# A spectral embedding kernel: centring of weights on VectorE, a transposed stationary tile, and another order of an image pair

## The chip, the cores and the metric

One core of one Trainium2 chip. The metric is the device time of the whole program in microseconds: the median of three runs. A profile is of one more execution, whose own time stands beside its span.

## What is computed

64 images of 64x64 pixels go through a Fourier network of 32 channels; its output and an embedding of 77 text tokens per image then pass through attention and a mixture of experts. Only the first part is touched. Cut to what matters:

```
h = layer_norm(x @ fc0_w + fc0_b)
for i in range(4):
    x1 = irfft2(per-mode product of the 24 x 12 low modes of rfft2(h) with w[i])   # 32x32 complex weights a mode
    x2 = einsum('bchw,oc->bohw', h, conv_w[i]) + conv_b[i]
    h  = layer_norm(x1 + x2)          # over the 32 channels, gain and bias
    if i < 3: h = gelu(h)
tokens = gelu(gelu(h @ fc1 + b1) @ fc2 + b2) @ fc3 + b3
```

The mean over output channels that the layer norm would subtract is taken out of the weights beforehand: each row of 32 output channels of `w` has its mean subtracted on the chip ("centring"), and the first of the two halves of each mode is multiplied by a sign column `sgn`.

## The kernel before

The program runs in stages: `stem` (the first layer norm and its transform), then three times `mix` (the product per mode, on TensorE) and a layer pass, then a fourth `mix`, `last_pass`, and the attention part. Work goes by **pairs** of images, 32 pairs `g` a pass; two pairs are a **couple** `i` (`p` = 0 is its even, `p` = 1 its odd pair), and each pair has two halves `h` of two units `u`. Every engine runs its own list of steps in order; `each_step` writes out the first two couples and loops over the rest, with `where(i, p, h, lag)` naming the pair that is so many halves behind. The order is written out by hand in each engine's `even` and `odd` (TensorE: `step(g)` in `layer`); semaphores hold the engines together.

In a layer pass a unit goes this way: TensorE widens the modes into PSUM (`widen`, L530) and adds the pointwise product (`conv`, L547); ScalarE squares (`square`, L903); VectorE sums (`reduce`, L1245, into `var[u]`); GpSimd raises to -0.5 (`rstds`, L1490, into `rstd[u]`); VectorE scales (`normalise`, L1259, which also frees the PSUM bank for the next `widen`), applies gain (L1316) and bias (L1323); ScalarE applies the gelu (L914). TensorE then transposes (`turn`, L594; ScalarE copies the result out in `hc_copy`, L928, and TensorE's next `turn` waits for that copy since all share `t_mid`) and transforms back to modes in two steps: `f1` (L618), a copy by ScalarE (`a_copy`, L944, into `asb`), and the y transform `f2` (L632), whose stationary operand is `asb[:, :, k]`, 32 columns that lie 24 elements apart. The coefficients of the next pair come from DRAM (`gin`), are copied by ScalarE (`coefficients`, L965 and L967), and `i1` (L558) uses them.

The weights of the next `mix` are brought in on the side, one chunk of 9 modes a couple:

- SyncE loads chunk `i` at the head of the couple (`load_w`, L372), once chunk `i-1` is signed (`w_cent`).
- VectorE sums it in the even pair (`w_sum`, L1353), after its second `normalise`.
- GpSimd scales the sums (L1500) and subtracts them (L1502) in the odd pair, between two of the powers.
- ScalarE multiplies the first half by `sgn` in the odd pair (`w_sign`, L974). In the stem GpSimd does that too (L1508).

Of the kernel before, what the change touches and what calls it, by code (L numbers as in the profile page):

```python
# [26 lines left out]
KX, KYH = 12, 12  # L27
# [57 lines left out]
def token_network(nc, t, tokens):  # L85


    with ExitStack() as ctx:
# [21 lines left out]
        asb = sb("asb", [128, C, 2 * KX])  # L110
# [6 lines left out]
        rstd = [sb(f"rstd{u}", [128, 16]) for u in range(2)]  # L117
# [377 lines left out]
        def _(pe):  # L495
# [127 lines left out]
            def f2(s, b, g, m):  # L623
# [4 lines left out]
                for a in range(6):  # L628
                    for c in range(2):
                        for part in range(2):  # L630
                            o, row = KY * (6 * m + a), 64 * c + 32 * part
                            last = nc.tensor.matmul(x_ps[row:row + 32, o:o + KY], asb[:, :, KX * m + 2 * a + c],  # L632
                                                    dy[:, part], start=True, stop=True, tile_position=(0, row))
# [84 lines left out]
            def layer(s):  # L718
# [7 lines left out]
                def step(g):  # L726
# [6 lines left out]
                    if older:  # L733
                        with where_older(g):
                            turn(s, 0, g - 2, 1, 1)
                            f2(s, 0, g - 2, 0)
                    if drain:
                        keep_awake(z_mid[0], 256, 1)
                    if old:
                        turn(s, 0, g - 1, 0, 0)  # L740
                    if older:
                        with where_older(g):
                            f2(s, 0, g - 2, 1)
                    if drain:
                        keep_awake(z_mid[0], 256, 1)
                    if old:
                        turn(s, 0, g - 1, 0, 1)
                    if drain:
                        keep_awake(z_mid[0], 512, 1)

                    if here:
                        widen(s, 0, g, 1)
                        conv(s, 0, g, 1)
                        with where_next(g):
# [133 lines left out]
        def _(act):  # L888
# [52 lines left out]
            def a_copy(s, g, j):  # L941

                act.wait_ge(a_psr, 2 * rank(s, g) + j + 1)
                nc.scalar.copy(asb[:, CH * j:CH * j + CH].rearrange("p c x -> p (c x)"), a_ps).then_inc(a_ready, 1)  # L944
# [24 lines left out]
            def w_sign(s, i):  # L969
# [3 lines left out]
                act.wait_ge(w_sub, 2 * k + 2)  # L973
# [21 lines left out]
            def stem():  # L995
                def step(i, p, h):
# [13 lines left out]
                    if h == 0 and (c := where(i, p, h, 3)):  # L1010
                        xk_copy(c[0])
                each_step(act, step, 3, 2)
# [3 lines left out]
            def layer(s):  # L1016
                def even(i, p):
# [7 lines left out]
                    if old:  # L1025
                        hc_copy(s, old[0], 0, 0)
# [1285 lines left out]
```

## Time and profile before

| | |
|---|---|
| median of three runs | 3182.53 us (3173.91 to 3184.05) |
| profiled execution | 3178.7 us, span 3176.9 us |
| busy share of the span | PE 89%, VectorE (DVE) 66%, ScalarE (ACT) 65%, GpSimd (POOL) 67% |
| granted TensorE clock, mean | 0.959 |
| stem | 0 to 240 us |
| layer passes | 292 to 746, 795 to 1252, 1285 to 1757 us |
| last pass, then attention | to about 2610 us, then to the end |

The engines are read against each other within a stage: each is in order, so its list of steps says what stands behind a wait. The stages before and after the layer passes contain the same instructions in the changed kernel, but for the centring in the stem and some waits. The granted clock of TensorE has two levels, 1.00 (2.4 GHz) and 0.50 (1.2 GHz).

### The profile page before, as it was taken

To read this page: it belongs to the slowest core of one execution; us is meant where nothing else is said; L and a number is where in the kernel's file an instruction comes from. 1 tells how busy PE (TensorE), PEld (TensorE's weight loads), DVE (VectorE), ACT (ScalarE), POOL (GpSimd) and SP (SyncE) were. 2 spreads that over 40 slices of the span, in tenths; PEclk is the share of its full clock that TensorE was granted. 3 is DMA by queue.
4 is the path that set the end of the run, shared out by engine and by line. 5 is a ranking of instruction groups with operands and counts; after the bars stand their busy time and mean duration, and the time that the engine had idled before them with its cause. 6 is when DMAs were issued, how large, how long until landed. Compare 5 with 4: busy or idle time off the path is not lost. (4 is left out here: it accounts for less than half of the span.)

```text
span 3176.9 us, 199484 instructions
## 1 busy us (share of the span) xinstructions
PE 2820.0 (89%) x85132; PEld 1925.4 (61%) x85132; DVE 2086.8 (66%) x3770; ACT 2075.8 (65%) x3500; POOL 2115.6 (67%) x1099
## 2 busy tenths in 40 slices
PE   6886999997899997799999689999999978999997
PEld 4555777775677776577777434444444425766665
DVE  7775888883688885588888344444444436777775
ACT  4663777773577775477776167777777764665664
POOL 3773999993899996599999244544445425666664
PEclk9997999998899999899999789999999998999998
DMA  5764666664466664466665411111112113111110
GB/s 159 229 224 152 180 183 185 183 184 137 142 185 183 179 184 159 135 184 187 182 179 159 132 47 57 58 59 56 59 52 61 50 26 78 31 30 30 30 30 24
DMA packets 237216, 379.88 MB, mean 120 GB/s; under 512 B 117378, under 2 KB 155074, under 8 KB 236818
## 3 DMA queue, kind: packets, MB, share of 16 engines
q1 hardware_dynamic: 225410, 363.99, 38.3%
q10 hardware_dynamic: 7920, 10.03, 1.0%
q0 software_dynamic: 3744, 3.84, 0.9%
q8 instruction: 104, 1.70, 0.2%
q14 instruction: 38, 0.31, 0.0%
HBM read 217.93 MB, written 159.83 MB: 119 GB/s over the span
## 5 line engine op out<-in xcount | busy, mean ns | idle before, releaser
L1490 POOL TENSOR_TENSOR rstd<-var,mhalf 128x16 f32<-128x16 f32 x512 | 1554.9, 3057 | 643.9 <-DVE var L1245 643.1
L1259 DVE TENSOR_TENSOR zt<-ps,rstd 128x512 f32<-128x512 f32 x512 | 345.2, 684 | 81.4 <-POOL rstd L1490 78.6
L547 PEld LDWEIGHTS ps<-cwl,hc 64*64 64x64 f32 x16384 | 273.4, 139 | 203.5 <-issue 203.5
L1245 DVE TENSOR_REDUCE var<-sq 128x16 f32<-128x528 f32 x384 | 267.9, 698 | 189.5 <-ACT sq L903 173.8
L530 PE MATMUL ps<-zb,ex 48*128 48x512 f32 x1024 | 300.8, 662 | 52.5 <-DVE zt L1259 22.9
L594 PE MATMUL ps<-ident,hp 128*128 128x128 f32 x1536 | 277.1, 304 | 46.7 <-ACT ho L928 41.5
L1080 ACT ACTIVATE a<-ps,fc1b 128x1024 f32<-128x1024 f32 x256 | 271.4, 1111 | 64.6 <-PE ps L816 64.6
L547 PE MATMUL ps<-cwl,hc 64*64 64x64 f32 x16384 | 309.2, 226 | 0.0
L558 PEld LDWEIGHTS ps<-dyi,gt 64*48 64x48 f32 x16384 | 215.7, 125 | 140.4 <-issue 140.3
L1316 DVE TENSOR_TENSOR zt<-zt,gbx 128x512 f32<-128x512 f32 x384 | 296.5, 772 | 5.6
L618 PE MATMUL ps<-dx,hp 128*32 128x24 f32 x24576 | 271.9, 193 | 31.4 <-issue 29.0
L903 ACT ACTIVATE sq<-ps 128x512 f32<-128x512 f32 x384 | 230.1, 600 | 87.9 <-PE ps L547 86.0
L618 PEld LDWEIGHTS ps<-dx,hp 128*32 128x32 f32 x24576 | 249.7, 110 | 53.2 <-issue 37.8
L1245 DVE TENSOR_REDUCE var<-sql 128x16 f32<-128x528 f32 x128 | 141.4, 1106 | 209.4 <-ACT sql L903 209.4
L914 ACT ACTIVATE hp<-zt 128x512 f32<-128x512 f32 x384 | 240.3, 629 | 59.0 <-DVE zt L1323 53.4
L1323 DVE TENSOR_TENSOR zt<-zt,gbx 128x512 f32<-128x512 f32 x384 | 264.9, 690 | 6.8
L558 PE MATMUL ps<-dyi,gt 64*48 64x32 f32 x16384 | 237.3, 210 | 29.6 <-ACT gt L967 15.9
L832 PE MATMUL ps<-a,fc 128*64 128x512 f32 x1024 | 253.8, 616 | 3.5 <-ACT a L1080 3.5
L594 PEld LDWEIGHTS ps<-ident,hp 128*128 128x128 f32 x1536 | 204.1, 197 | 72.3 <-ACT ho L928 43.7
L928 ACT COPY ho<-ps 128x512 f32<-128x512 f32 x384 | 226.6, 590 | 12.0 <-PE ps L594 11.4
L2147 POOL TENSOR_TENSOR sm<-sm,mx 128x952 f32<-128x952 f32 x96 | 170.6, 1777 | 91.5 <-DVE mx L2058 91.5
L944 ACT COPY asb<-ps 128x384 f32<-128x384 f32 x192 | 92.0, 479 | 212.7 <-PE ps L618 212.6
(200 smaller groups left out, 4847.5 us busy)
## 6 DMA issues: line engine op xcount, KB each, us to landing
h_scratch<-ho SPq DMA_DIRECT2D x256, 512.0 KB
hc<-h_scratch SPq DMA_DIRECT2D x256, 512.0 KB, 4.4
wsb<-in_w SPq DMA_DIRECT2D x64, 288.0 KB
gin<-g_scratch SPq DMA_DIRECT2D x252, 72.0 KB
gin<-g_scratch SPq DMA_DIRECT2D x504, 36.0 KB
wc<-expert_scratch SPq DMA_DIRECT2D x64, 129.0 KB, 2.6
g_scratch<-hp SPq DMA_DIRECT2D x32, 192.0 KB, 3.9
g_scratch<-hp ACTq DMA_DIRECT2D x32, 192.0 KB, 4.3
```

The source lines that it names most:

```text
L530: nc.tensor.matmul(main_ps(s, h, u), ex[k], zb[b][k, h, :], start=True, stop=False, skip_group_check=True, tile_position=(64 * u, 0))
L547: last = nc.tensor.matmul(main_ps(s, h, u)[64 * m:64 * m + 64, r:512:8], hc[b][k, 8 * h + r, 64 * m:64 * m + 64], cwl[k], start=False, sto ...
L558: last = nc.tensor.matmul(z[c][64 * u:64 * u + 2 * TRIG, 32 * col:32 * col + 32], gt[b][rows, k].rearrange("k n s a -> k (n s a)"), dyi[ro ...
L594: last = nc.tensor.transpose(t_mid[:, 128 * a:128 * a + 128], src, ident[:])
L618: last = nc.tensor.matmul(a_ps[row:row + 32, 2 * KX * k:2 * KX * k + 2 * KX], hp[b][:, u, CH * j + k].rearrange("p v r -> p (v r)"), dx[:, ...
L832: last = nc.tensor.matmul(f2_ps[64 * v:64 * v + 64, u, :], fc2[:], a1[:, 2 * u + v, :], start=True, stop=True, tile_position=(0, 64 * v))
L1080: nc.scalar.activation(a1[:, 2 * u:2 * u + 2, :], f1_ps[:, 2 * u:2 * u + 2, :], ACT.Gelu, bias=fc1b[:]).then_inc(a1_ready, 1)
L1245: nc.vector.tensor_reduce(dst, src, axis=AX.X, op=ALU.add).then_inc(var_ready, 1)
L1259: nc.vector.tensor_tensor(by_px(zt[h][:, u]), by_px(main_ps(s, h, u)), scale, ALU.mult).then_inc(norm_ready, 1)
L1316: nc.vector.tensor_tensor(z, z, channels(s, 0).unsqueeze(2).to_broadcast([128, C, 16]), ALU.mult).then_inc(gain_ready, 1)
L1323: nc.vector.tensor_tensor(z, z, channels(s, 1).unsqueeze(2).to_broadcast([128, C, 16]), ALU.add).then_inc(zt_ready, 1)
L1490: nc.gpsimd.tensor_tensor(rstd[u][:], var[u][:], mhalf[:], ALU.pow).then_inc(rstd_ready, 1)
```

## The change

Four edits at once:

1. **Centring on VectorE.** GpSimd's three instructions go. VectorE's new `w_centre` does scale and subtraction in one `scalar_tensor_tensor`, in the odd pair. `w_sign` stays on ScalarE, now in the stem too. `w_sum` moves to the head of VectorE's even pair, and waits for `w_sub` and no more for the sign.
2. **Stationary columns.** `asb` is laid out `[24, 32]` instead of `[32, 24]`, so that `f2` reads 32 consecutive columns and `a_copy` reads PSUM with a step.
3. **Order.** TensorE: both halves of `f2` together, and the second `turn` behind the second `conv`. ScalarE: a square ahead of the first `hc_copy`, a gelu in the odd pair, `a_copy` of the second half last. VectorE: reductions and norms interleaved in another way.
4. **Four tiles of scales**, `rstd[h][u]`.

```diff
-        asb = sb("asb", [128, C, 2 * KX])
+        asb = sb("asb", [128, 2 * KX, C])
...
-        rstd = [sb(f"rstd{u}", [128, 16]) for u in range(2)]
+        rstd = [[sb(f"rstd{h}{u}", [128, 16]) for u in range(2)] for h in range(2)]
...
-                            last = nc.tensor.matmul(x_ps[row:row + 32, o:o + KY], asb[:, :, KX * m + 2 * a + c],
+                            last = nc.tensor.matmul(x_ps[row:row + 32, o:o + KY], asb[:, KX * m + 2 * a + c],
...
                             turn(s, 0, g - 2, 1, 1)
                             f2(s, 0, g - 2, 0)
+                            f2(s, 0, g - 2, 1)
                     if drain:
-                        keep_awake(z_mid[0], 256, 1)
+                        keep_awake(z_mid[0], 256, 2)
                     if old:
                         turn(s, 0, g - 1, 0, 0)
-                    if older:
-                        with where_older(g):
-                            f2(s, 0, g - 2, 1)
-                    if drain:
-                        keep_awake(z_mid[0], 256, 1)
-                    if old:
-                        turn(s, 0, g - 1, 0, 1)
                     if drain:
                         keep_awake(z_mid[0], 512, 1)
-
                     if here:
                         widen(s, 0, g, 1)
                         conv(s, 0, g, 1)
+                    if old:
+                        turn(s, 0, g - 1, 0, 1)
+                    if here:
                         with where_next(g):
                             i1(s, g + 1, 0, CH)
...
-                nc.scalar.copy(asb[:, CH * j:CH * j + CH].rearrange("p c x -> p (c x)"), a_ps).then_inc(a_ready, 1)
+                nc.scalar.copy(asb[:, :, CH * j:CH * j + CH], a_ps.rearrange("p (c x) -> p x c", c=CH)).then_inc(a_ready, 1)
...
-                act.wait_ge(w_sub, 2 * k + 2)
+                if s is STEM and isinstance(i, int) and i == 0:
+                    act.wait_ge(late_in, NLATE)
+                act.wait_ge(w_sub, k + 1)
...
+                    if p == 1 and h == 1 and behind(i, p, h, 0, 2):
+                        w_sign(STEM, i)
...
-                    if old:
-                        hc_copy(s, old[0], 0, 0)
                     if here:
                         square(s, here[0], 0, 1)
                     if here and nxt:
                         coefficients(s, nxt[0], 1)
                     if old:
-                        gelu(s, old[0], 1, 0)
+                        hc_copy(s, old[0], 0, 0)
                     if older:
                         x_copy(s, older[0])
                     if old:
-                        gelu(s, old[0], 1, 1)
+                        gelu(s, old[0], 1, 0)
...
                     if old:
+                        gelu(s, old[0], 1, 1)
                         hc_copy(s, old[0], 0, 1)
-                        a_copy(s, old[0], 0)
                     if here:
                         square(s, here[0], 1, 1)
+                    if old:
+                        a_copy(s, old[0], 0)
                     if nxt:
                         z_copy(s, nxt[0])
                     if old:
                         hc_copy(s, old[0], 1, 0)
-                        a_copy(s, old[0], 1)
+                    if here:
+                        gelu(s, here[0], 0, 0)
                     if here and p == 1:
                         w_sign(s, i)
                     if here:
-                        gelu(s, here[0], 0, 0)
                         gelu(s, here[0], 0, 1)
+                    if old:
+                        a_copy(s, old[0], 1)
...
-                    dve.wait_ge(w_cent, COUPLES * s + i)
+                    dve.wait_ge(w_sub, COUPLES * s + i)
...
+            def w_centre(s, i):
+
+                chunk = wsb[:, bass.ds(i * WCH, WCH)]
+                dve.wait_ge(w_mean, COUPLES * s + i + 1)
+                nc.vector.scalar_tensor_tensor(chunk, wmean[:].unsqueeze(3).to_broadcast([128, WCH, 2, C]), -1.0 / C, chunk,
+                                               ALU.mult, ALU.add).then_inc(w_sub, 1)
...
+                    if here and p == 0:
+                        w_sum(s, i)
+                    if here and p == 1:
+                        w_centre(s, i)
                     if old:
                         normalise(s, *old, 0)
+                        gain(s, *old, 0)
                     if here:
                         reduce(s, *here, 0)
                     if old:
-                        gain(s, *old, 0)
+                        normalise(s, *old, 1)
                         bias(s, *old, 0)
-                        normalise(s, *old, 1)
-                    if here and p == 0:
-                        w_sum(s, i)
-                    if old:
-                        gain(s, *old, 1)
                     if here:
                         reduce(s, *here, 1)
                     if old:
+                        gain(s, *old, 1)
                         bias(s, *old, 1)
```

VectorE's `odd` gets `z_copy` ahead of the first bias, and its second reduction ahead of the second norm.

VectorE at the head of a couple in the loop of a layer pass, before (`zt1` is the second half of the pair before, `sq0` the first unit of this pair, `wmean<-wsb` the sum of the chunk of weights):

```order
L1259 TENSOR_TENSOR zt1<-ps,rstd0 128x512
L1238 ISA
L48 REGISTER_ALU
L1245 TENSOR_REDUCE var0<-sq0 128x16
L1316 TENSOR_TENSOR zt1<-zt1,gbx 128x512
L1323 TENSOR_TENSOR zt1<-zt1,gbx 128x512
L1249 REGISTER_ALU
L1259 TENSOR_TENSOR zt1<-ps,rstd1 128x512
L1350 ISA
L1353 ISA
L1353 TENSOR_REDUCE wmean<-wsb 128x18
L1316 TENSOR_TENSOR zt1<-zt1,gbx 128x512
```

The same place in the changed kernel:

```order
L1355 ISA
L1355 TENSOR_REDUCE wmean<-wsb 128x18
L1251 ISA
L48 REGISTER_ALU
L1261 TENSOR_TENSOR zt1<-ps,rstd10 128x512
L1318 TENSOR_TENSOR zt1<-zt1,gbx 128x512
L1240 ISA
L48 REGISTER_ALU
L1247 TENSOR_REDUCE var0<-sq0 128x16
L1251 REGISTER_ALU
L1261 TENSOR_TENSOR zt1<-ps,rstd11 128x512
L1325 TENSOR_TENSOR zt1<-zt1,gbx 128x512
```

The sum of the chunk, which waits for its load, has moved from behind five instructions to the head; two norms and a reduction now stand behind it.

ScalarE in the even pair of the changed kernel (`ho0<-ps` is the copy that the `turn` behind the second `conv` waits for; before, it stood between `gt0<-gin` and `sq1<-ps`):

```order
L899 ACTIVATE sq0<-ps 128x16x32
L917 REGISTER_ALU
L924 COPY ho1<-ps 128x512
L958 ISA
L961 COPY gt0<-gin 128x64x6
L899 ACTIVATE sq1<-ps 128x16x32
L963 ACTIVATE gt0<-gin,side 128x64x6
L48 REGISTER_ALU
L917 ISA
L924 COPY ho0<-ps 128x512
```

The copy has moved behind a square and the second copy of the coefficients.

## Rows read from the trace of the kernel before

**Rows 1.** Windows: 330 to 702 us, all engines' busy time, count, clock, DMA
```profile
330.00:702.00 372.00, 352.82 (x16995) 286.30 (x16997) 309.63 (x471) 272.23 (x498) 353.31 (x136) 1.00 0.63 183
```
**Rows 2.** Windows of L1490 alone (GpSimd's powers): stretch, its length, busy time, count, clock, DMA
```profile
330.00:700.00 370.00, 327.73 (x107) 1.00 0.63 183
```
**Rows 3.** Timeline of GpSimd (start, duration, ...): two scalings of sums, three couples apart
```profile
610.44 0.56 POOL L1500 TENSOR_SCALAR wmean<-wmean 128x18 f32<-128x18 f32 x1
...
693.73 0.56 POOL L1500 TENSOR_SCALAR wmean<-wmean 128x18 f32<-128x18 f32 x1
```
**Rows 4.** Timeline of TensorE from the head of a couple, 451 to 466 us
```profile
451.38 1.16 PE L547 MATMUL ps<-cwl,hc 64*64 64x64 f32 x64
...
456.54 0.72 PE L594 MATMUL ps<-ident,hp 128*128 128x128 f32 x4 [0.88 <-ACT ho L928]
457.19 1.13 PE L530 MATMUL ps<-zb,ex 48*128 48x512 f32 x4
...
459.49 1.64 PE L558 MATMUL ps<-dyi,gt 64*48 64x32 f32 x128
...
465.56 0.64 PE L547 MATMUL ps<-cwl,hc 64*64 64x64 f32 x28
```
**Rows 5.** Timeline of ScalarE, 450 to 458 us
```profile
450.50 0.54 ACT L974 ACTIVATE wsb<-wsb,sgn  x1
...
455.14 0.88 ACT L965 COPY gt<-gin 128x384 f32<-128x384 f32 x1 [1.31 <-DMA gin<-g_scratch]
455.92 0.57 ACT L928 COPY ho<-ps 128x512 f32<-128x512 f32 x1
456.40 0.59 ACT L903 ACTIVATE sq<-ps 128x512 f32<-128x512 f32 x1
456.89 0.94 ACT L967 ACTIVATE gt<-gin,side 128x384 f32<-128x384 f32 x1
```
**Rows 6.** Timeline of SyncE's issue of the chunk of weights, same couple
```profile
451.36 0.37 SPq L372 DMA_DIRECT2D wsb<-in_w  x1
```
**Rows 7.** Timeline of VectorE, same couple
```profile
452.06 0.69 DVE L1259 TENSOR_TENSOR zt<-ps,rstd 128x512 f32<-128x512 f32 x1 [0.25 <-POOL rstd L1490]
...
455.96 0.74 DVE L1353 TENSOR_REDUCE wmean<-wsb 128x18 f32 x1
456.62 0.68 DVE L1316 TENSOR_TENSOR zt<-zt,gbx 128x512 f32<-128x512 f32 x1
```
**Rows 8.** Timeline, another couple: SyncE's issue of the chunk
```profile
1070.76 0.37 SPq L372 DMA_DIRECT2D wsb<-in_w  x1
```
**Rows 9.** The same couple, VectorE: the sum that waited for the chunk
```profile
1075.36 0.75 DVE L1353 TENSOR_REDUCE wmean<-wsb 128x18 f32 x1 [0.17 <-DMA wsb<-in_w]
```
**Rows 10.** The same couple, TensorE: a wait, and what ran after it
```profile
1076.16 0.71 PE L594 MATMUL ps<-ident,hp 128*128 128x128 f32 x4 [1.35 <-ACT ho L928]
...
1077.86 1.98 PE L547 MATMUL ps<-cwl,hc 64*64 64x64 f32 x64
1079.60 2.37 PE L558 MATMUL ps<-dyi,gt 64*48 64x32 f32 x128
```
**Rows 11.** TensorE in the last pass behind a longer wait
```profile
1877.85 2.08 PE L530 MATMUL ps<-zb,ex 48*128 48x512 f32 x4 [2.63 <-DVE zt L1259]
```
**Rows 12.** Windows behind the waits of rows 10 and 11 (columns as rows 1)
```profile
1078.00:1081.00 3.00, 3.00 (x136) 3.00 (x139) 1.63 (x3) 1.81 (x4) 2.70 (x1) 0.50 0.00 0
...
1877.00:1883.50 6.50, 5.65 (x72) 2.83 (x74) 1.76 (x3) 1.48 (x3) 0.00 (x0) 0.50 0.07 13
```
**Rows 13.** Weight loads by line: duration in ns, min/median/max
```profile
L632 PEld LDWEIGHTS ps<-dy,asb x9216: 138/164/168, 315.2 to 1756.3; 128*32 128x32 f32 x197
...
L618 PEld LDWEIGHTS ps<-dx,hp x24576: 106/109/159, 301.3 to 1754.0; 128*32 128x32 f32 x200
```
**Rows 14.** Timeline, 444 to 446 us: GpSimd's subtraction and VectorE's gain
```profile
444.58 1.16 POOL L1502 TENSOR_TENSOR wsb<-wsb,wmean 128x576 f32 x1 [0.22 <-POOL wmean L1500]
...
444.86 1.42 DVE L1316 TENSOR_TENSOR zt<-zt,gbx 128x512 f32<-128x512 f32 x1
```

More of the change, by code:

```diff
@@ L1253, in normalise @@
                     by_px = lambda tile: tile.rearrange("p (v c r) -> p v c r", v=2, c=C)
-                    scale = rstd[u][:].rearrange("p (v r) -> p v r", v=2).unsqueeze(2).to_broadcast([128, 2, C, 8])
+                    scale = rstd[h][u][:].rearrange("p (v r) -> p v r", v=2).unsqueeze(2).to_broadcast([128, 2, C, 8])
                 else:
@@ L1257, in normalise @@
                     by_px = lambda tile: tile.rearrange("p (c n) -> p c n", c=C)
-                    scale = rstd[u][:].unsqueeze(1).to_broadcast([128, C, 16])
+                    scale = rstd[h][u][:].unsqueeze(1).to_broadcast([128, C, 16])
                 nc.vector.tensor_tensor(by_px(zt[h][:, u]), by_px(main_ps(s, h, u)), scale, ALU.mult).then_inc(norm_ready, 1)
@@ L1367, in step @@
                         w_sum(STEM, i)
+                    if p == 1 and h == 0 and here:
+                        w_centre(STEM, i)
                 for i in range(2):
@@ L1401, in odd @@
                         reduce(s, *here, 0)
-                    if old:
-                        bias(s, *old, 0)
                     if nxt := where(i, p, 0, -2):
@@ L1406, in odd @@
                     if old:
-                        normalise(s, *old, 1)
+                        bias(s, *old, 0)
                     if here:
@@ L1410, in odd @@
                     if old:
+                        normalise(s, *old, 1)
                         gain(s, *old, 1)
@@ L1488, in rstds, with run_pass @@
                 pool.wait_ge(var_ready, 4 * rank(s, g) + 2 * h + u + 1)
-                nc.gpsimd.tensor_tensor(rstd[u][:], var[u][:], mhalf[:], ALU.pow).then_inc(rstd_ready, 1)
-            def w_centre(s, i):
-                k = COUPLES * s + i
-                chunk = wsb[:, bass.ds(i * WCH, WCH)]
-                if s is STEM and isinstance(i, int) and i == 0:
-                    pool.wait_ge(late_in, NLATE)
-                pool.wait_ge(w_mean, k + 1)
-                waits_apart(pool, passed)
-                nc.gpsimd.tensor_scalar(wmean[:], wmean[:], 1.0 / C, None, ALU.mult).then_inc(w_sub, 1)
-                pool.wait_ge(w_sub, 2 * k + 1)
-                nc.gpsimd.tensor_tensor(chunk, chunk, wmean[:].unsqueeze(3).to_broadcast([128, WCH, 2, C]),
-                                        ALU.subtract).then_inc(w_sub, 1)
-                if s is not STEM:
-                    return
-                pool.wait_ge(w_sub, 2 * k + 2)
-                waits_apart(pool, passed)
-                nc.gpsimd.tensor_tensor(chunk[:, :, 0, :], chunk[:, :, 0, :], sgn[:].unsqueeze(2).to_broadcast([128, WCH, C]),
-                                        ALU.mult).then_inc(w_cent, 1)
-            def run_pass(s, final=False):
+                nc.gpsimd.tensor_tensor(rstd[h][u][:], var[u][:], mhalf[:], ALU.pow).then_inc(rstd_ready, 1)
+            def run_pass(s):
                 def step(i, p, h):
@@ L1515, in step @@
                             rstds(s, 2 * i + p, h, u)
-                            if p == 1 and h == 0 and u == 0 and not final:
-                                w_centre(s, i)
                 each_step(pool, step, 0, 2)
@@ L1524, in stem @@
                     for j in range(4):
-                        if j == 1:
-                            w_centre(STEM, i)
                         if i < 2:
@@ L1552, in _ @@
             nc.gpsimd.tensor_tensor(tstat[:], tstat[:], tmhalf[:], ALU.pow).then_inc(trstd_ready, 1)
-            run_pass(LAYERS, final=True)
+            run_pass(LAYERS)
 BLK = TOK // 3
```

## The prediction

> **What bounds the kernel now.** I read first the windows of each stage, then within the layer passes the timelines of one couple, engine by engine, then the waits that stand in them. The change touches the stem and the three layer passes (292 to 1757 us); the last pass and attention run the same steps.
>
> In a steady stretch of a layer pass [rows 1] TensorE is busy 352.8 of 372 us and GpSimd 353.3; VectorE 309.6 (83%), ScalarE 272.2 (73%). GpSimd's load is the powers: 327.73 us for 107 of them, 3.06 us each [rows 2], eight a couple, and once a couple the centring. Three couples take 693.73 - 610.44 = 83.29 us, so a couple takes 27.76 us [rows 3]. Both TensorE and GpSimd are within some 5% of full, and what decides is whether the in-order lists still meet.
>
> The couple that I follow begins with the first `conv` at E = 451.38 [rows 4]. The reader is to see four times after E. The second `turn` starts at E+5.16, after a wait of 0.88 for ScalarE's copy; the second `widen` starts at E+5.81; `i1` starts at E+8.11; the next pair's first `conv` starts at E+14.18, so the odd pair has 27.76 - 14.18 = 13.58.
>
> **Centring leaves GpSimd.** Its two instructions (0.56 and 1.16 us with a gap, about 1.95 a couple) go [rows 3, 14]. VectorE's gain beside the subtraction took 1.42 instead of 0.68 [rows 7, 14]; that 0.74 goes too. VectorE gets one instruction over 576 elements; no row has it, so I bound it by the gain over 512 (0.68) and the sum over the same 576 (0.74), and take 0.74 because the size is the same. VectorE's busy time stays equal. GpSimd's floor falls from 8 x 3.06 + 1.95 = 26.4 to 24.5 us a couple. That is a gain of up to 1.95 a couple only where GpSimd sets the pace, and below I find that it no longer does: it is covered by a wait of VectorE.
>
> One rule speaks against the move. Rows 14 show the gain held 0.74 us by GpSimd's subtraction; but beside the powers, which fill GpSimd nearly always [rows 1, 2], the gain keeps 0.68 [rows 7]. So I price contention of the new instruction with a power at nothing. The Trainium skill (SBUF — State Buffer, "Who interferes with whom") says that a VectorE instruction with two SBUF inputs and a GpSimd instruction that reads SBUF exclude each other for the whole instruction; by that the centring could wait for a whole power. The rows agree with it for the subtraction and not for the power; the price is among the rivals.
>
> **The sum moves to the head of VectorE's list.** This is the step on which I forecast. The chunk of weights is loaded when the one before is signed: the sign ends at 450.50 + 0.54 = 451.04 [rows 5], SyncE issues at 451.36 [rows 6]. How long until it can be used is seen where the sum waited for it: issued 1070.76, sum started 1075.36, 4.6 us [rows 8, 9]. In my couple too the sum starts 455.96 - 451.36 = 4.6 after the issue [rows 7]. So now the sum meets its data with next to no wait, because five instructions of VectorE stand ahead of it. VectorE itself was free at 452.06 - 0.25 = 451.81, E+0.43 [rows 7].
>
> In the changed order nothing stands ahead, and the load cannot start sooner: the sign stays at the end of the odd pair (a gelu is now ahead of it, a copy of `asb` behind it; taken as equal). So the sum starts at E+4.6 and VectorE stands still for some 4.1 us. Behind it wait the first norm, its gain, the first reduction and the second norm, and TensorE's second `widen` waits for that norm. Five instructions at a spacing of 0.66 (455.96 to 456.62, rows 7), the last counted to its end, are 3.4: norm done at E+8.0, `widen` at E+8.05 instead of E+5.81, **+2.2**. The powers of this half, too, start later, but they then run beside TensorE's later work. A sum 3.2 us after the issue (my low end, a third less than seen) would still give +0.8; with 5.5 us it is +3.1.
>
> **The second `turn` moves behind the second `conv`.** In the even pair it is now behind the late `widen`: 456.54 to 457.19, **+0.65**. In the odd pair, which has no sum, the copy it waits for now stands behind a square and the second copy of the coefficients, and the first waits for its DMA (1.31 us, until E+3.76) [rows 5]. The square costs 0.48 (455.92 to 456.40) and the coefficients 0.84 to 0.94, so the copy ends 1.35 later and the `turn` starts at about E+6.5, `i1` at E+7.15. With the 6.07 from `i1` to the next `conv` [rows 4] the odd pair is 13.2 instead of 13.58, **-0.4**; against this very pair's `i1` at 8.11 it would be -0.95, my other end.
>
> **Consecutive columns.** A load of 32 strided columns takes 164 ns, of 32 consecutive ones 109 [rows 13]. 96 such loads a pair, four column groups side by side, give up to 96 x 0.055 / 4 = 1.3 us a pair; the low end is nothing. I cost it at nothing: in the even pair `f2` stands ahead of the late `widen`, in the odd one ahead of the late `turn`. Without that cover it would be worth up to 96 x 1.3 = 127 us. ScalarE's strided read for `a_copy` I price at nothing too (bounds -0.1 to +0.1 us; its squares read PSUM in steps and take 0.59, rows 5).
>
> **The clock.** TensorE now waits from about E+4 to E+8. Behind a wait of 1.35 us `conv` took 1.98 and `i1` 2.37, and the granted clock was 0.50 (1.2 GHz) [rows 10, 12]; usual are 1.16 and 1.64 [rows 4]. Behind 2.63 us it was 0.50 for a window of 6.5 us [rows 11, 12]. I expect that in each couple. 4.35 us for 2.80 is a factor of 1.55, so 6.5 us at the lower level lose 2.3; about 0.7 of the stretch falls into the wait or into slack ahead of the next norm: **+1.6**. Bounds: nothing, and +3.7 (a lower stretch of some 10 us).
>
> **Sum.** A couple: +2.2 + 0.65 - 0.4 + 1.6 = +4.05, so 31.8 us. 15 couples in each of three passes have their load behind a sign (the first chunk's is early): 45 x 4.05 = +182. The first couples gain about 1 each, -3. Stem: 16 x 0.74 for VectorE's centring against as much contention removed, 0 (-10 to +15). Last pass: only the names of the scale tiles change, 0. That is +180 on the profiled 3178.7, thus 3359; the median of the runs is 3.8 higher, and I predict **3362 us**. With the low ends of the first three and a clock term of 1.5 it is +90, without the clock 45 x (0.8 + 0.65 - 0.95) = +22; with the high ones (+3.1 + 0.65 - 0.4 + 3.0) +285.
>
> **Rivals.** Changes of 0.3% (10 us) are about what a measurement of this kernel can tell.
>
> - *The wait, but a warm clock.* As above without the clock: 45 x (0.5 to 2.45) = +22 to +110, 3204 to 3293. For it: waits of 1.35 us mostly leave the clock alone. Against: the wait is three times that. Chance 0.20.
> - *The wait is absorbed or absent: faster.* VectorE is idle 17%, 4.6 us a couple, which is as much as the stall; or the load comes much sooner. It decides where the second norm is in time for `widen`, for which the sum must start before about E+2.4. Then both pairs are 13.2: 48 x (27.76 - 26.4) = -65, 3117; if ScalarE's late copy hides too, GpSimd's 24.5 sets the pace: 48 x 3.3 = -156, 3026. Against it: rows 8 and 9, 4.6 us for the load, and nothing in the change that starts it sooner. Chance 0.17.
> - *Exclusion by the power.* VectorE's centring waits up to 3.06 us each time: 48 x 3.06 = +147 without my stall, 3330; on top of it the two hardly add up to more than the upper bound. Against: gains of 0.68 beside powers. Chance 0.03. (It is the rule named above.)
> - *Gains and losses cancel*, within 10 us: 0.05. Small slower mixtures: 0.02.
>
> My forecast has 0.53, with 3270 to 3465 as its own range. Slower by over 0.3%: 0.53 + 0.20 + 0.03 + 0.02 = 0.78; same 0.05; faster 0.17. The range leaves out the faster case and a few hundredths above: 3170 to 3470.
>
> **What would show it.** Right: VectorE's sum waits some 4 us for the DMA once a couple; the second `widen` of the even pair waits for a norm; granted clock near 0.8 in the layer passes; couples of about 32 us; powers with idle time ahead. The `turn` behind the second `conv` waits 1 us for ScalarE's copy in odd pairs. Wrong: the sum starts within a microsecond of the previous bias, or the load is issued well ahead of the couple's first `conv`; `f2`'s loads still at 164 ns; the centring well over 0.8 us; a stem that moved by more than 15 us.

## The result and the profile after

| | before | after |
|---|---|---|
| median of the runs, us | 3181.95 | 3317.78 (3313.14 to 3324.99, 4 runs) |
| ratio to before | | 1.0434, 95% interval [1.0404, 1.0464] |
| the profiled execution's own time, us | 3178.7 | 3313.1 |
| its span, us | 3176.9 | 3311.3 |
| mean granted clock | 0.959 | 0.926 |
| a couple in the steady part of the three passes (mean from the third to the last sum of a pass), us | 27.71 / 27.83 / 27.75 | 31.47 / 31.3 / 31.06 |

The changed kernel is 4.3% slower. The time lies in the range of the forecast, 44 us below its value: +136 us where +180 was written.

The window of [rows 1] in the kernel after (TensorE, its weight loads, VectorE, ScalarE, GpSimd with their counts; granted clock; DMA share; GB/s), and below it GpSimd's powers alone, as [rows 2]:

```profile
330.00:702.00 372.00, 312.87 (x14896) 245.41 (x14898) 275.60 (x427) 235.23 (x437) 279.77 (x95) 0.90 0.56 161
...
330.00:700.00 370.00, 277.77 (x95) 0.90 0.56 161
```

TensorE went from 352.8 to 312.9 us busy, GpSimd from 353.3 to 279.8: both engines that were nearly full now stand still, so the time went into a wait and not into work. The waits of the same stretch (us in total, times, longest) name it:

```profile
POOL rstd L1501 <- DVE var L1247: 92.0, 39, 5.6
DVE wmean L1355 <- DMA wsb<-in_w: 61.8, 12, 5.8
PEld ps L530 <- DVE zt L1261: 53.8, 12, 5.0
PE ps L530 <- DVE zt L1261: 51.5, 12, 4.8
```

Twelve couples, twelve waits of VectorE's sum for the chunk of weights, 5.15 us each; twelve waits of TensorE's `widen` for VectorE's normalisation, 4.3 us each; and GpSimd waits for the variances. It is one chain: DMA, sum, norm, `widen`. The couple that stands where the one of [rows 4 to 7] stood, TensorE from its first `conv` (E = 455.21):

```profile
455.21 1.16 PE L547 MATMUL ps<-cwl,hc 64*64 64x64 f32 x64
...
458.00 0.69 PE L594 MATMUL ps<-ident,hp 128*128 128x128 f32 x4
463.34 2.08 PE L530 MATMUL ps<-zb,ex 48*128 48x512 f32 x4 [4.65 <-DVE zt L1261]
465.34 1.98 PE L547 MATMUL ps<-cwl,hc 64*64 64x64 f32 x64
467.26 1.03 PE L594 MATMUL ps<-ident,hp 128*128 128x128 f32 x4
468.22 1.64 PE L558 MATMUL ps<-dyi,gt 64*48 64x32 f32 x128
...
474.27 1.16 PE L547 MATMUL ps<-cwl,hc 64*64 64x64 f32 x64
...
487.03 1.16 PE L547 MATMUL ps<-cwl,hc 64*64 64x64 f32 x64
```

SyncE and then VectorE in the same couple:

```profile
455.48 0.37 SPq L372 DMA_DIRECT2D wsb<-in_w  x1
...
459.99 0.75 DVE L1355 TENSOR_REDUCE wmean<-wsb 128x18 f32 x1 [5.43 <-DMA wsb<-in_w]
460.66 0.68 DVE L1261 TENSOR_TENSOR zt<-ps,rstd 128x512 f32<-128x512 f32 x1
461.38 0.69 DVE L1318 TENSOR_TENSOR zt<-zt,gbx 128x512 f32<-128x512 f32 x1
461.99 0.70 DVE L1247 TENSOR_REDUCE var<-sq 128x16 f32<-128x528 f32 x1
462.60 0.68 DVE L1261 TENSOR_TENSOR zt<-ps,rstd 128x512 f32<-128x512 f32 x1
```

The reader is to see the load issued at 455.48, the sum at 459.99 (4.5 us later, as in [rows 6 to 9]), four instructions behind it, and `widen` at 463.34, E+8.13. The even pair takes 474.27 - 455.21 = 19.06 us, the odd one 12.76. Behind the wait the next three steps of TensorE take about 1.5 to 1.8 times as long (`widen` 2.08 for 1.13, `conv` 1.98 for 1.16, `turn` 1.03 for 0.71), and the granted clock in windows of the same couple goes with it; the last of them holds the return to full speed, at which `i1` takes 1.64 again:

```profile
460.00:463.00 3.00, 0.00 (x0) 0.00 (x0) 2.97 (x5) 2.29 (x5) 0.24 (x1) 0.71 0.59 240
463.00:466.00 3.00, 2.66 (x28) 1.16 (x32) 2.97 (x6) 0.63 (x1) 3.00 (x2) 0.50 0.00 0
466.00:470.00 4.00, 4.00 (x208) 3.60 (x204) 1.94 (x4) 2.09 (x4) 3.68 (x2) 0.74 0.00 0
```

The two other parts did as described. Here are the loads of `f2` (line L632; nothing else in the y transform changed) and the centring on VectorE. The first row gives the busy time in us and the mean in ns, the second min/median/max in ns:

```profile
L632 PEld LDWEIGHTS ps<-dy,asb 128*32 128x32 f32 x9216 | 87.8, 109 | 15.7 <-ACT asb L940 4.4 <-issue 0.3
```

```profile
L1362 DVE SCALAR_TENSOR_TENSOR wsb<-wmean,wsb x64: 749/751/754, 25.2 to 1866.1; 128x576 f32 x53, 128x576 f32<-128x576 f32 x11
```

**Where the 134 us of the spans are.** From the first to the last of the 16 sums of a pass, the three passes take 475.6, 477.9 and 471.7 us, before 424.5, 429.4 and 422.3: +51.1, +48.5, +49.4, together +149. The first sum of the first pass starts earlier, though, and so does the last one of the stem. VectorE after:

```profile
212.95 0.75 DVE L1355 TENSOR_REDUCE wmean<-wsb 128x18 f32 x1
...
266.96 0.75 DVE L1355 TENSOR_REDUCE wmean<-wsb 128x18 f32<-128x576 f32 x1 [3.39 <-DMA wsb<-in_w]
```

and before:

```profile
224.60 0.75 DVE L1353 TENSOR_REDUCE wmean<-wsb 128x18 f32 x1 [0.87 <-DMA wsb<-in_w]
...
281.41 0.74 DVE L1353 TENSOR_REDUCE wmean<-wsb 128x18 f32<-128x576 f32 x1
```

The stem's last sum starts 12 us sooner and the first one of the pass 14. So 149 - 14 = 135 is the difference of the spans, to a microsecond; from the last sum to the end both kernels take 1459 us.

### The profile page after: what moved, and what is told of

Same layout as the page of the kernel before. It is cut to its first block and busy times, and to the rows that moved or that the text cites. A ratio compares the mean times of both kernels' runs of the same rounds, so it can differ in the third digit from the quotient of the medians.

```text
span 3311.3 us, 199145 instructions
## 1 busy us (share of the span) xinstructions
PE 2815.9 (85%) x85132; PEld 1891.7 (57%) x85132; DVE 2094.8 (63%) x3834; ACT 2069.5 (62%) x3516; POOL 1957.3 (59%) x955
## 5 line engine op out<-in xcount | busy, mean ns | idle before, releaser
L1501 POOL TENSOR_TENSOR rstd<-var,mhalf 128x16 f32<-128x16 f32 x512 | 1510.7, 2970 | 932.8 <-DVE var L1247 932.2
L530 PE MATMUL ps<-zb,ex 48*128 48x512 f32 x1024 | 333.4, 729 | 235.3 <-DVE zt L1261 203.9
L547 PEld LDWEIGHTS ps<-cwl,hc 64*64 64x64 f32 x16384 | 304.4, 153 | 229.4 <-issue 229.4
L547 PE MATMUL ps<-cwl,hc 64*64 64x64 f32 x16384 | 342.3, 241 | 0.0
L594 PE MATMUL ps<-ident,hp 128*128 128x128 f32 x1536 | 288.4, 314 | 9.4 <-issue 5.2
L1318 DVE TENSOR_TENSOR zt<-zt,gbx 128x512 f32<-128x512 f32 x384 | 264.8, 690 | 10.3
L1325 DVE TENSOR_TENSOR zt<-zt,gbx 128x512 f32<-128x512 f32 x384 | 263.8, 687 | 6.6
L530 PEld LDWEIGHTS ps<-zb,ex 48*128 48x128 f32 x1024 | 89.0, 206 | 312.6 <-DVE zt L1261 242.6
L558 PE MATMUL ps<-dyi,gt 64*48 64x32 f32 x16384 | 244.8, 213 | 25.8 <-ACT gt L963 17.3
L594 PEld LDWEIGHTS ps<-ident,hp 128*128 128x128 f32 x1536 | 211.1, 198 | 52.7 <-issue 19.1
```

The lines of the kernel that those rows point to most:

```text
L530: nc.tensor.matmul(main_ps(s, h, u), ex[k], zb[b][k, h, :], start=True, stop=False, skip_group_check=True, tile_position=(64 * u, 0))
L547: last = nc.tensor.matmul(main_ps(s, h, u)[64 * m:64 * m + 64, r:512:8], hc[b][k, 8 * h + r, 64 * m:64 * m + 64], cwl[k], start=False, sto ...
L558: last = nc.tensor.matmul(z[c][64 * u:64 * u + 2 * TRIG, 32 * col:32 * col + 32], gt[b][rows, k].rearrange("k n s a -> k (n s a)"), dyi[ro ...
L594: last = nc.tensor.transpose(t_mid[:, 128 * a:128 * a + 128], src, ident[:])
L1318: nc.vector.tensor_tensor(z, z, channels(s, 0).unsqueeze(2).to_broadcast([128, C, 16]), ALU.mult).then_inc(gain_ready, 1)
L1325: nc.vector.tensor_tensor(z, z, channels(s, 1).unsqueeze(2).to_broadcast([128, C, 16]), ALU.add).then_inc(zt_ready, 1)
```

## The experiments

My theory: the sum at the head of VectorE's list, which waits for a load that cannot start sooner, is the loss, and about 1.6 us a couple of it is the lower clock behind the wait. The rivals: centring on VectorE itself, ScalarE's late copy, and the new orders as a whole. Pair lengths below are means over the 12 middle couples of each pass (36 in all), from one `widen` at a pair's head to the next: before 13.86 (even) and 13.89 (odd), after 18.60 and 12.71.

**Undo the sum's place alone.** The changed kernel, `w_sum` back behind the second norm and the first bias.

```diff
-                    if here and p == 0:
-                        w_sum(s, i)
                     if here and p == 1:
                         w_centre(s, i)
 ...
                         bias(s, *old, 0)
+                    if here and p == 0:
+                        w_sum(s, i)
```

> The changed kernel with the sum of the chunk back behind the second norm and first bias of the even pair; all else as changed. Theory (the sum at the head of VectorE's list waits about 5 us for its chunk, TensorE's second widen waits for it, and the clock falls behind that wait): the wait for the chunk falls below 0.5 us, no stretch at the lower clock in the steady couples, a couple takes 26.6 us instead of 30.9, and the time is 3318 - 45 x 4.3 = 3125 us (3090 to 3160), below the kernel before. Rival (the new order as a whole, or centring on VectorE, costs the time): over 3250 us.

Measured: 3118.02 us (3112.85 to 3120.25), ratio 0.9804 [0.978, 0.9828]. The couple is 26.6 us, 200 us less than in the changed kernel, and faster than the kernel before. GpSimd's powers in the windows of [rows 1, 2]:

```profile
330.00:702.00 372.00, 342.31 (x17611) 272.51 (x17611) 327.69 (x506) 276.49 (x520) 362.09 (x114) 1.00 0.64 188
...
330.00:700.00 370.00, 360.09 (x113) 1.00 0.64 189
```

GpSimd is busy 97% of the stretch: now the powers set the pace, and the clock in this stretch is full.

**Add the sum's place alone to the kernel before.**

```diff
                     here, old = where(i, p, 0, 0), where(i, p, 0, 1)
+                    if here and p == 0:
+                        w_sum(s, i)
                     if old:
                         normalise(s, *old, 0)
 ...
                         normalise(s, *old, 1)
-                    if here and p == 0:
-                        w_sum(s, i)
-                    if old:
                         gain(s, *old, 1)
```

> The kernel before with nothing changed but the place of the sum: at the head of VectorE's even pair. Centring stays on GpSimd, the order of TensorE and ScalarE and the layout of asb stay. Theory: the move alone costs 2.2 us of TensorE's wait and 1.6 us of lower clock a couple, 45 x 3.8 = 170: 3350 us (3280 to 3400). Rival (the move hurts only together with the new order): within 30 us of 3182.

Measured: 3357.08 us, ratio 1.0547 [1.0515, 1.0578]; even pairs 18.07 us, odd pairs 13.84. VectorE's sum, and the `widen` that is late for it:

```profile
447.71 0.76 DVE L1353 TENSOR_REDUCE wmean<-wsb 128x18 f32 x1 [3.51 <-DMA wsb<-in_w]
```

```profile
451.65 1.91 PE L530 MATMUL ps<-zb,ex 48*128 48x512 f32 x4 [2.38 <-DVE zt L1259]
```

This one step costs +175 us in the old order and +200 in the new one. In the old order it lengthens the even pair alone (+4.2 us); the odd pair behind the wait keeps its 13.84 us.

**Take the wait's cause away instead.** The changed kernel, sum at the head, but SyncE issues the next chunk's load in the odd pair, once the chunk ahead of it is summed, and no longer once it is signed.

```diff
-                    if p == 0 and h == 0 and behind(i, p, h, 0, 2):
+                    if p == 0 and h == 0 and isinstance(i, int) and i == 0:
                         load_w(s, i)
+                    if p == 1 and h == 0 and behind(i, p, h, 0, 2) and not (isinstance(i, int) and i == COUPLES - 1):
+                        load_w(s, i + 1, summed=True)
 ...
-            def load_w(s, i):
+            def load_w(s, i, summed=False):
-                if not (isinstance(i, int) and i == 0 and isinstance(s, int) and s == 0):
+                if summed:
+                    sp.wait_ge(w_mean, s * COUPLES + i)
+                    waits_apart(sp, passed)
+                elif not (isinstance(i, int) and i == 0 and isinstance(s, int) and s == 0):
                     sp.wait_ge(w_cent, s * COUPLES + i)
```

> The changed kernel with the sum still at the head, but SyncE issues the load of the next chunk in the odd pair of a couple, once the chunk before is summed, so some 20 us ahead of its own sum. Theory (it is the load's lateness, not the place of the sum): no wait for the chunk, as e1_sum_back, 3125 us (3085 to 3160). Rival A (VectorE's load of work at the head delays the norms by itself): at least 30 us slower than e1_sum_back. Rival B (the new order costs): over 3250 us.

Measured: 3116.13 us, ratio 0.9793 [0.9765, 0.9822]. Issue and sum, the latter without a wait in its row:

```profile
448.57 0.37 SPq L375 DMA_DIRECT2D wsb<-in_w  x1
...
461.03 0.75 DVE L1360 TENSOR_REDUCE wmean<-wsb 128x18 f32 x1
```

The sum may stand at the head, if its data is there. Three runs from three sides: the wait for the load is the cause. This run and the first one cannot be told apart, and both beat both kernels of the case.

**Centring alone, on the kernel before.** `w_centre` on VectorE at the head of the odd pair as in the change, with the change's waits; GpSimd's three instructions gone; the stem's sign on ScalarE; the orders, the layout of `asb` and the place of the sum old. The two places in the layer pass:

```diff
+                    if here and p == 1:
+                        w_centre(s, i)
                     if old:
                         normalise(s, *old, 0)
 ...
-                            if p == 1 and h == 0 and u == 0 and not final:
-                                w_centre(s, i)
```

> The kernel before with centring alone moved: w_centre on VectorE in the odd pair, the stem's sign on ScalarE, the sum where it was. Order and layout as before. Theory: GpSimd falls from 97% of a couple to some 90%, and the stem ends 14 us sooner as in the changed kernel; TensorE, whose order is the old one, then sets the pace at about 27 us: 3179 - 14 - 48 x 0.75 = 3129 us (3105 to 3150). Rival A (TensorE set the pace all along): stem only, 3160 to 3170. Rival B (exclusion of VectorE's new instruction by the powers, up to 3 us each): over 3190.

Measured: 3173.35 us (10 runs), ratio 0.9965 [0.9948, 0.9982]. The theory missed, and what came is near rival A: the couples stay at 27.86, 28.35 and 27.88, and what is won is the stem, whose last sum starts at 212.4 instead of 224.6. GpSimd was relieved and waited. The waits of its layer pass show on what:

```profile
DVE var L1249 <- ACT sq L903: 59.1, 65, 2.2
ACT asb L944 <- PE ps L618: 50.8, 40, 1.8
PEld ps L547 <- issue: 40.9, 54, 0.8
POOL rstd L1505 <- DVE var L1249: 37.0, 40, 1.6
```

GpSimd's power waits for VectorE's variance, that for ScalarE's square, and ScalarE stands in a copy that waits for TensorE. So GpSimd's load did not set the old kernel's pace. That this chain from engine to engine did is my reading of the waits.

**Consecutive columns alone, on the kernel before.**

```diff
-        asb = sb("asb", [128, C, 2 * KX])
+        asb = sb("asb", [128, 2 * KX, C])
 ...
-                nc.scalar.copy(asb[:, CH * j:CH * j + CH].rearrange("p c x -> p (c x)"), a_ps).then_inc(a_ready, 1)
+                nc.scalar.copy(asb[:, :, CH * j:CH * j + CH], a_ps.rearrange("p (c x) -> p x c", c=CH)).then_inc(a_ready, 1)
```

> The kernel before with the layout of asb alone changed: f2 reads 32 consecutive columns, a_copy writes and reads in steps. The loads of f2 fall from 164 to 109 ns as in the changed kernel. Theory A (GpSimd's powers and centring, 26.4 us a couple, set the pace before): 3175 to 3190 us. Theory B (TensorE sets part of the pace, up to 1.3 us a pair saved, half of it seen): 3120 to 3165 us.

Measured: 3197.64 us, ratio 1.005 [1.0026, 1.0074]: slower by 0.5% with faster loads, and above what either theory allowed. In the first pass TensorE, done sooner, waits longer for ScalarE's copy ahead of the second `turn`:

```profile
410.04 0.80 PE L594 MATMUL ps<-ident,hp 128*128 128x128 f32 x4 [1.50 <-ACT ho L928]
```

and behind this one the granted clock was 0.50 for 6.8 us. Nine such stretches fall between 330 and 690 us; its couples there are 29.16 us, in the other two passes 27.7 as before.

**Both together, old orders** (the edits of the last two runs).

> e7_before_centring with the consecutive columns of asb too; the order of the pair is the old one. Against e1_sum_back (3118) it tells what the new order is worth. Theory A (GpSimd's powers set the pace in e1_sum_back, 97% busy, so the order gives little): 3110 to 3130. Theory B (the order is what lets TensorE's saved time be used; in e5_before_columns it turned into waits and a lower clock): 3135 to 3170.

Measured: 3180.45 us (10 runs), ratio 0.9998 [0.9975, 1.0022], above the range of either theory, though B is right in kind. The run with the sum put back has the new orders of TensorE, ScalarE and VectorE and the four tiles of scales besides, and takes 3118: together those are worth 62 us, as long as the sum does not wait.

**The new orders with strided columns** (the first run with the old layout of `asb`).

> e1_sum_back with asb laid out as before, so f2 reads strided columns again (164 ns a load). Theory A (TensorE needs 0.85 us more a pair and it is on the path): 3118 + 96 x 0.4 = 3155 us (3140 to 3190). Theory B (the powers set the pace, TensorE has room): 3110 to 3128.

Measured: 3127.28 us, ratio 0.9832 [0.9803, 0.986]; couples 26.64, 26.57 and 26.89. So the columns bring 9 us in the new order, whose powers set the pace either way; the intervals of the two ratios (0.9804 and 0.9832) overlap, so that even these 9 are not certain.

**TensorE's order back, the rest new** (on the early-load version).

```diff
                             turn(s, 0, g - 2, 1, 1)
                             f2(s, 0, g - 2, 0)
+                    if drain:
+                        keep_awake(z_mid[0], 256, 1)
+                    if old:
+                        turn(s, 0, g - 1, 0, 0)
+                    if older:
+                        with where_older(g):
                             f2(s, 0, g - 2, 1)
                     if drain:
-                        keep_awake(z_mid[0], 256, 2)
+                        keep_awake(z_mid[0], 256, 1)
                     if old:
-                        turn(s, 0, g - 1, 0, 0)
+                        turn(s, 0, g - 1, 0, 1)
                     if drain:
                         keep_awake(z_mid[0], 512, 1)
+
                     if here:
                         widen(s, 0, g, 1)
                         conv(s, 0, g, 1)
-                    if old:
-                        turn(s, 0, g - 1, 0, 1)
-                    if here:
```

> The early-load version (3116) with TensorE's own order of a pair as it was before the change (first turn between the two y transforms, second turn ahead of the second widen); ScalarE's and VectorE's orders stay the changed ones. Theory A (the orders pay only together: ScalarE now makes the copy of the first turn behind its second square, and the second turn, which overwrites the same bank, stands ahead of the second widen again, so TensorE waits for it at the head of each second conv): 1 to 2 us a couple slower, 3160 to 3210, with waits of TensorE for ScalarE's copy ahead of the turn. Theory B (TensorE's order is free, VectorE's order with gain behind normalise is what pays): 3110 to 3125.

Measured: 3434.97 us, ratio 1.0793 [1.0763, 1.0823]. Theory A in kind, but not in size, +319 us on the early-load version where +44 to +94 were expected: even pairs 16.0 us, odd pairs 17.9. TensorE's second `turn` in a pair, and ScalarE ahead of it:

```profile
476.61 0.71 PE L599 MATMUL ps<-ident,hp 128*128 128x128 f32 x4 [1.85 <-ACT ho L933]
```

```profile
473.88 0.88 ACT L970 COPY gt<-gin 128x384 f32<-128x384 f32 x1 [0.50 <-DMA gin<-g_scratch]
474.66 0.59 ACT L908 ACTIVATE sq<-ps 128x512 f32<-128x512 f32 x1
475.15 0.93 ACT L972 ACTIVATE gt<-gin,side 128x384 f32<-128x384 f32 x1
475.98 0.58 ACT L933 COPY ho<-ps 128x512 f32<-128x512 f32 x1
```

The copy that frees the bank stands behind the square and the coefficients; `turn` must have it, and now `widen` and `conv` stand behind `turn`. With TensorE's new order the same late copy costs nothing (next run), so the two belong together. The other parts of ScalarE's and VectorE's orders were not put back one by one.

**The late copy in the new order.** The early-load version, ScalarE's `hc_copy(s, old[0], 0, 0)` back ahead of `square(s, here[0], 0, 1)`.

```diff
+                    if old:
+                        hc_copy(s, old[0], 0, 0)
                     if here:
                         square(s, here[0], 0, 1)
                     if here and nxt:
                         coefficients(s, nxt[0], 1)
-                    if old:
-                        hc_copy(s, old[0], 0, 0)
```

> The early-load version (3116) with ScalarE's first copy of the even pair back ahead of its second square, where it stood before the change. Theory A (with the second turn behind the second conv nothing waits for that copy, as the odd pair's 12.76 us showed, and the powers of GpSimd set the pace): no difference, 3112 to 3122. Theory B (the copy's place delays the turns and through them the copies behind): 0.4 us a pair back, 36 us over 90 pairs, about 3080. Theory C (the square is now late, and with it variance, power and normalisation, which stand on the chain): about 0.5 us a couple slower, 3138.

Measured: 3122.85 us (5 runs), ratio 0.9802 [0.9783, 0.982], beside 0.9793 [0.9765, 0.9822] without it: no difference, couples 26.7 to 27.0. Theory A: with `turn` behind `conv` the place of this copy does not matter.

**How much is the clock?** First try: the changed kernel with four matmuls of 512 columns that compute nothing ahead of the late `widen`, in even pairs only, for which TensorE's loop had to be written out by couples.

```diff
-                def step(g):
+                def step(g, awake=False):
 ...
+                    if awake:
+                        keep_awake(z_mid[0], 512, 4)
                     if here:
                         widen(s, 0, g, 1)
 ...
-                with pe.Fori(1, PAIRS) as g:
-                    step(g)
+                step(1)
+                with pe.Fori(1, COUPLES) as i:
+                    step(2 * i, awake=True)
+                    step(2 * i + 1)
```

> The changed kernel with four matmuls of 512 columns on a free PSUM bank (3.8 us at the full clock) ahead of the second widen of every even pair from the second couple on, where TensorE waits 4.65 us; to place them TensorE's loop is written out by couples. Nothing of the computation changes. Theory (the lower clock behind the wait is its own term, about 2 us a couple on the path): no stretches at the lower clock, the wait for the norm stays but is filled, 45 x 2 = 90 us less: 3228 us (3205 to 3260). Rival (the clock costs nothing, what is slow then is hidden in slack): 3318 within 15.

Measured: 4225.55 us, ratio 1.3283 [1.324, 1.3322]. It told nothing of the clock, so I ran its control, the same loop without the matmuls:

> The changed kernel with TensorE's loop written out by couples (its body twice as long), and no added matmul: the control for the run with matmuls in the even pair's wait, which took 4226 us. Theory A (the doubled body is what made that run slow: TensorE waits for its instructions, 83 us of issue waits on weight loads there): couples of about 50 us again and 4100 to 4250 us. Theory B (the added matmuls did it, by holding the array or the bank they write): couples of 31.4 us, 3318 us.

Measured: 4177.27 us, ratio 1.3112 [1.3063, 1.316], couples of 50 us. Theory A: the loop's body did it, and the added matmuls next to nothing (48 us). TensorE in that control, and the instruction queues' part of the page (packets, MB, share), of the control first and then of the changed kernel:

```profile
470.28 0.63 PE L618 MATMUL ps<-dx,hp 128*32 128x24 f32 x27 [5.18 <-issue]
```

```profile
q8 instruction: 635, 10.40, 1.1%
```

```profile
q8 instruction: 104, 1.70, 0.2%
```

TensorE waits up to 5.8 us for its own instructions in the midst of a group of matmuls, and one instruction queue carries six times the bytes.

So the second try left the loop alone and put six such matmuls into every pair.

```diff
+                    if not edge:
+                        keep_awake(z_mid[0], 512, 6)
                     if here:
                         widen(s, 0, g, 1)
```

> The changed kernel with six matmuls of 512 columns that compute nothing (1.3 us at full clock) ahead of the second widen in every pair of the layer passes, in the same loop by pairs. In the even pair they stand where TensorE waits 4.65 us for the late normalisation; in the odd pair they are pure work. Theory A (the wait costs most of its price through the low clock behind it, 2.07 us a couple from the rows at both levels): the idle gap is cut below what lowers the clock, so the even pair loses 2.07 us and the odd pair gains 1.28: couples 30.7 us instead of 31.4, about 3285 us. Theory B (the lateness itself is the price and the clock a side effect that the next wait absorbs): nothing is won back and 1.28 us a couple is paid, 32.7 us a couple, about 3378 us. Under 3318 speaks for A, over 3350 for B.

Measured: 3512.47 us, ratio 1.1015 [1.0992, 1.1038]. The sum was off: I took such a matmul for 0.21 us, but each stands in the trace as two of 0.44, so that the six are 5.3 us and fill the even pair's wait to the end. VectorE's wait is as it was:

```profile
453.00 5.32 PE L506 MATMUL ps<-ident 128*128 128x512 f32 x12
458.24 1.13 PE L530 MATMUL ps<-zb,ex 48*128 48x512 f32 x4
459.30 1.16 PE L547 MATMUL ps<-cwl,hc 64*64 64x64 f32 x64
```

```profile
454.03 0.75 DVE L1357 TENSOR_REDUCE wmean<-wsb 128x18 f32 x1 [5.16 <-DMA wsb<-in_w]
```

Both ranges written ahead missed, since both rested on that size. With the right size the run still tells the two apart. The odd pair pays for the matmuls: 12.71 to 17.83, +5.1. The even pair's wait ahead of `widen` was 4.2 us on average (the mean idle time in the 36 even pairs), and is now 5.3 us of matmuls; so it should have grown by 1.1 if the clock cost nothing. It shrank, 18.60 to 17.46, and the granted clock in the window of [rows 1] was 1.00, where the changed kernel had 0.90. By this the clock was worth 1.14 + 1.1 = 2.2 us of a couple. The changed kernel alone gives less, 18.60 - 12.71 - 4.2 = 1.7. Both are estimates: between 1.7 and 2.2, in a couple that lost 3.56 us on balance.

## Why the prediction was right, and where it was off

- *What bounds the kernel*: half right. I took both TensorE and GpSimd as near full and looked for the list that no longer meets; that GpSimd's load did not hold the pace, the run with centring alone showed afterwards (27.86 us with 2 us less work on GpSimd).
- *Centring, 0.74 us on VectorE, contention with a power nothing*: 0.751 in the median of 64 rows, min 749 and max 754 ns, and 48 of the 64, all but the stem's, ran wholly inside a power. The exclusion named by the Trainium skill (SBUF — State Buffer, "Who interferes with whom") did not hold VectorE up here; its rival is refuted. The 12 powers around a centring in the window of [rows 1] took 2.90 us, the usual time. With the sum put back, the powers that touch one took 3.36 to 3.88 us; whether the centring does that is open.
- *The sum waits for its load; `widen` at E+8.05*: measured E+8.13; sum at E+4.78 for E+4.6; sum 4.5 us behind the issue. This is the step on which the direction rested, and three runs confirm it.
- *Second `turn` behind `conv`, +0.65 in the even pair*: 467.26 to 468.22 is 0.96, for it ran at the slow clock.
- *Odd pair -0.4, consecutive columns nothing*: these two terms failed together. The odd pair moved by -1.18 (13.89 to 12.71), beyond my other end of -0.95. I covered the shorter `f2` with a second `turn` that would wait for ScalarE's copy. TensorE's `turn` did not wait at all in the odd pair from 474.27 to 487.03, so nothing covered `f2`, which went from two groups of 0.97 us to one of 1.02. Before, in the odd pair that begins at 465.56, and after:

```profile
467.31 0.97 PE L632 MATMUL ps<-dy,asb 128*32 128x24 f32 x48
...
468.86 0.97 PE L632 MATMUL ps<-dy,asb 128*32 128x24 f32 x48
```

```profile
476.02 1.02 PE L632 MATMUL ps<-dy,asb 128*32 128x24 f32 x96
```

  These 0.9 us are most of the 1.18. That it is the columns and not the stall ahead is borne out by the run with the sum's place alone: it has a stall too (2.38 us in the row shown), with strided columns and the old order, and its odd pair keeps 13.84. It is a reading all the same, since no run has the changed kernel with strided columns. In the even pair `f2` ends in front of the wait, and the columns bring nothing, as I had it. Where the powers set the pace they bring at most 9 us, and alone in the old order they cost 0.5%. The copy's lateness was misjudged too: the coefficients waited 0.21 us for their DMA in this odd pair, where I had carried over the 1.31 of [rows 5].
- *Clock +1.6*: 1.7 by the changed kernel and 2.2 by the run with matmuls in each pair, so somewhat too small. The sign that I gave for it, a granted clock near 0.8 in the layer passes, did not come: it was 0.90.
- *Sum*: forecast +4.05 a couple. In the middle couples even pairs +4.74 and odd ones -1.18 make +3.56; over the 15 couples with a late load of each pass +3.3, since the first ones lose less, so 149 us instead of 182 - 3.
- *Stem 0*: it was -12 by the stem's last sum and -14 by the first one of the pass, outside my own end of -10. With centring alone it is -12, so it is GpSimd's part in the stem that went; which of its waits, or whether its hold on VectorE, no run tells.
- *The 44 us between forecast and time*: some 30 are the couples (the odd pair's miss outweighs an even pair that lost 0.3 more than forecast, and the first couples lost less), and 14 the stem. The range held because these stayed small beside the wait and the clock.
- *Rivals*: "warm clock" (3204 to 3293) fails by the windows at 0.50; "absorbed" fails by the 5.15 us wait. The second described, though, what the kernel would be without the wait: I had 3117 for a load in time and an odd pair of 13.2 twice, and that version measured 3116. So close a number is luck in part: its couples took 26.6 for 26.4, and the stem gave the 12 us that I had at nothing.

## What to carry to other kernels

Put nothing that waits for a DMA at the head of an in-order engine's list unless the load was issued a full latency ahead: the price is the wait, plus what the slower clock adds behind it, and it falls on whoever reads that engine's next results. A stall covers savings only on its own side: price an edit in each half of the loop, also in the half without the wait. A good reordering and a bad single step can come in one edit (here -62 and +200 us), so take it apart before it is kept or thrown away. Orders of engines that hand a buffer to one another are best changed and undone together: TensorE's alone put back cost 319 us here.

## What the runs showed of the hardware that I had not expected

- A faster load can slow a kernel: with `f2`'s loads at 113 instead of 164 ns (medians) a wait of TensorE reached 1.50 us, and 6.8 us at half clock followed; 29.16 us a couple instead of 27.7 in that pass. In the kernel before, a wait of 1.35 us had the same sequel [rows 10, 12].
- A loop of TensorE with a body twice as long took 50 instead of 31 us a couple, with waits "issue" of up to 5.8 us amid the matmuls and 10.40 instead of 1.70 MB on an instruction queue. Why is open; no run varied its length in steps.
- A power of GpSimd over the same 128x16 does not always take the same time: 2.89 to 3.88 us in the window of [rows 1] of the changed kernel and of the one with the sum put back. The mean of a power was 277.77 / 95 = 2.92 us in the changed kernel (VectorE busy 275.6 of 372 us), 327.73 / 107 = 3.06 before (309.6) and 360.09 / 113 = 3.19 with the sum put back (327.7). That looks as if VectorE's density did it, but two runs go against it: 332.94 / 106 = 3.14 with centring alone (308.0), and 294.36 / 94 = 3.13 with the sum's place alone (268.7). No run varied it by itself, so the cause is open.
